# One level of Strassen's algorithm in the two 4096-by-4096 layers of token tiles 1 to 3, and a new order of the projections

## What was changed

In tiles 1 to 3 the large layers are computed by one level of Strassen's algorithm: the weight matrix is cut by even and odd groups of outputs and inputs, the tokens into two halves of 512, and two output groups take seven products of 16 matmuls. The first two pairs of outputs of layer h2 keep the plain form (NPLAIN). VectorE makes the sums of the inputs (X1, X3, X4, X6, X7), and puts the products together (`quarters`), with ScalarE copying two of them out of PSUM and applying Gelu. The sums of the weights are made by VectorE in tile 0, which stays plain, from the slabs in the ring, and go to DRAM in bf16 (30 steps of seven units of 128x2048); later tiles load units into a ring of five. In the first stage the order of transposes, projections, statistics and evictions is changed, ten x blocks are buffered in place of eight, wv comes in four parts, and the bias table's way through DRAM is spread between the stores of the batches.

```diff
 NRING = 4
+NUNIT = 5
+NPLAIN = 2
+UT = 32 + 16 * 7 + 4 * NPLAIN + (16 - NPLAIN) * 7 + 16
+STEPS = 16 + 16 - NPLAIN
...
+    cmbd = nc.dram_tensor("cmbd", [STEPS, 7, 128, 2048], BF16, kind="Internal")
...
+        P = sb("P", [128, 16 * TOK], BF16, 64 * KB)
+        X1, X3, X4, X6, X7 = [sb(n, [128, 16 * 512], BF16, (96 + 16 * i) * KB)
+                              for i, n in enumerate(("X1", "X3", "X4", "X6", "X7"))]
+        unit = [sb(f"unit{i}", [128, 2048], BF16, (176 + 4 * i) * KB) for i in range(NUNIT)]
...
+        MADE = [(0, c) for c in range(16)] + [(1, c) for c in range(NPLAIN, 16)]
...
+            for k, (layer, c) in enumerate(MADE):
+                n = 16 + 32 * layer + 2 * c
+                for e in range(2):
+                    sync.wait_ge(w_ld[(n + e) % NRING], 16 * ((n + e) // NRING + 1))
+                sync.dma_start(cmbd[k, 2, :, :], ring[(n + 1) % NRING][:, 2048:4096]).then_inc(pl_st[k % 2], 16)
+                sync.dma_start(cmbd[k, 3, :, :], ring[n % NRING][:, 0:2048]).then_inc(pl_st[k % 2], 16)
+                for i, j in enumerate((0, 1, 4, 5, 6)):
+                    sync.wait_ge(cmb, 5 * k + i + 1)
+                    sync.dma_start(cmbd[k, j, :, :], stg[(5 * k + i) % 6][:, :]).then_inc(
+                        cmb_st[(5 * k + i) % 6], 16)
...
+            def values(g):
+                if g >= 2:
+                    tensor.wait_ge(v_add, g - 1)
+                for ic in range(8):
+                    if g == 0 and ic % 2 == 0:
...
+                        ins = tensor.matmul(
+                            bank(2 * (g % 2) + dv),
+                            xnf[g // 4 % 2][:, ic * 512 + g % 4 * 128:ic * 512 + (g % 4 + 1) * 128],
+                            wvb[:, ic * 1024 + dv * 512:ic * 1024 + (dv + 1) * 512],
+                            start=(ic == 0), stop=(ic == 7))
+                ins.then_inc(v_mm, 1)
+
+            tensor.wait_ge(sid_ld, 16)
+            for g in range(4):
+                transposes(g)
+            qk(0)
+            for g in range(3):
+                values(g)
+            transposes(4)
+            transposes(5)
+            values(3)
+            transposes(6)
+            transposes(7)
+            for t8 in range(1, NT8):
+                g = 4 * t8
+                qk(t8)
+                if t8 <= 2:
+                    bias(t8 - 1)
+                values(g)
+                if t8 < NT8 - 1:
+                    transposes(g + 4)
+                values(g + 1)
+                if t8 < NT8 - 1:
...
+            def step(t, layer, c):
+
+                u0, no = u_step(t, layer, c), step_no(t, layer, c)
+                a = 7 * (c if layer == 0 else c - NPLAIN)
+                right = ((lambda k: P[:, k * 512:(k + 1) * 512], lambda k: P[:, (16 + k) * 512:(17 + k) * 512])
+                         if layer == 0 else
+                         (lambda k: H[:, 2 * k * TOK:2 * k * TOK + 512],
+                          lambda k: H[:, (2 * k + 1) * TOK + 512:(2 * k + 2) * TOK]))
...
+                for j in range(7):
...
+                        back, which = (a + j - 8) // 7, (a + j - 8) % 7
+                        no0 = step_no(t, layer, back if layer == 0 else back + NPLAIN)
+                        if which < 2:
+                            tensor.wait_ge(m_cp, 2 * no0 + which + 1)
+                        else:
+                            tensor.wait_ge(quad, 8 * no0 + (4, 6, 5, 7, 8)[which - 2])
+                    elif layer == 1:
...
+                        if c == 0 and j < 2:
+                            tensor.wait_ge(s1_mul, 32 * (t + 1) + 2 * k + 1 + j)
+                        elif c == 0 and j == 2:
+                            tensor.wait_ge(x_sum, 16 * t + k + 1)
+                        if layer == 1 and c == NPLAIN and j >= 2 and k == 0:
+                            tensor.wait_ge(x2_sum, 5 * t + j - 1)
+                        ins = tensor.matmul(
+                            bank((first_bank(t) + a + j) % 8), unit[(u0 + j) % NUNIT][:, k * 128:(k + 1) * 128],
+                            right[j](k), start=(k == 0), stop=(k == 15))
+                    ins.then_inc(u_done, 1)
+
...
+                    step(t, 0, c)
+
...
+                    if o == 0:
+                        tensor.wait_ge(m_cp, 2 * step_no(t, 0, 15) + 1)
...
+                        loaded(u)
+                        for k in range(16):
+                            if o == 0:
+                                tensor.wait_ge(gel_q, 4 * (STEPS * t + k) + 3 + e)
                             for th in range(2):
+                                at = (2 * k + e) * TOK + th * 512
                                 ins = tensor.matmul(
-                                    bank(2 * (hi % 4) + th), ring[n % NRING][:, kc * 128:(kc + 1) * 128],
-                                    hin[:, kc * TOK + th * 512:kc * TOK + (th + 1) * 512],
-                                    start=(kc == 0), stop=(kc == 31))
...
+            def quarters(t, layer, c):
+
+                no, u0 = step_no(t, layer, c), u_step(t, layer, c)
+                a = 7 * (c if layer == 0 else c - NPLAIN)
+                if no >= 1:
+                    scalar.wait_ge(gel_q, 4 * no)
+                for j, slot in ((0, 3), (1, 2)):
+                    scalar.wait_ge(u_done, u0 + j + 1)
+                    scalar.activation(ct[slot][:, :], bank((first_bank(t) + a + j) % 8), AF.Copy).then_inc(m_cp, 1)
+                for k, (e, th, slot, at) in enumerate(((1, 0, 0, 1), (0, 1, 1, 2), (0, 0, 2, 7), (1, 1, 3, 8))):
+                    o = 2 * c + e
+                    out = (H[:, o * TOK + th * 512:o * TOK + (th + 1) * 512] if layer == 0 else h2_at(o, th))
+                    scalar.wait_ge(quad, 8 * no + at)
+                    scalar.activation(out, ct[slot][:, :], AF.Gelu,
+                                      scale=scl[:, 64 + 32 * layer + o:65 + 32 * layer + o]).then_inc(gel_q, 1)
+
+            for tk in range(1, NTILE):
...
+            for k, (layer, c) in enumerate(MADE):
+                n = 16 + 32 * layer + 2 * c
+                for e in range(2):
+                    vector.wait_ge(w_ld[(n + e) % NRING], 16 * ((n + e) // NRING + 1))
+                top, low = ring[n % NRING], ring[(n + 1) % NRING]
+                a11, a12, a21, a22 = top[:, 0:2048], top[:, 2048:4096], low[:, 0:2048], low[:, 2048:4096]
+                for i, (p, q, op) in enumerate(((a21, a22, ALU.add), (a11, a12, ALU.add), (a11, a22, ALU.add),
+                                                (a12, a22, ALU.subtract), (a21, a11, ALU.subtract))):
+                    at = 5 * k + i
+                    if at >= 6:
+                        vector.wait_ge(cmb_st[at % 6], 16 * (at // 6))
+                    vector.tensor_tensor(stg[at % 6][:, :], p, q, op).then_inc(cmb, 1)
...
+            def sums(t, c):
+
+                b11, b22 = P[:, c * 512:(c + 1) * 512], P[:, (16 + c) * 512:(17 + c) * 512]
+                cols = slice(c * 512, (c + 1) * 512)
+                vector.wait_ge(s1_mul, 32 * (t + 1) + 2 * c + 2)
+                vector.tensor_tensor(X4[:, cols], b21[:, :], b11, ALU.subtract)
+                vector.tensor_tensor(X3[:, cols], b12[:, :], b22, ALU.subtract)
+                vector.tensor_tensor(X1[:, cols], b11, b22, ALU.add)
+                vector.tensor_tensor(X7[:, cols], b21[:, :], b22, ALU.add)
+                vector.tensor_tensor(X6[:, cols], b11, b12[:, :], ALU.add).then_inc(x_sum, 1)
...
+                vector.wait_ge(m_cp, 2 * no + 1)
+                free(0)
+                vector.tensor_tensor(ct[0][:, :], ct[3][:, :], m4, ALU.add).then_inc(quad, 1)
+                vector.wait_ge(u_done, u0 + 4)
+                vector.wait_ge(m_cp, 2 * no + 2)
+                free(1)
+                vector.tensor_tensor(ct[1][:, :], ct[2][:, :], m3, ALU.add).then_inc(quad, 1)
+                vector.wait_ge(u_done, u0 + 5)
+                vector.tensor_tensor(ct[2][:, :], m1, ct[2][:, :], ALU.subtract).then_inc(quad, 1)
+                vector.wait_ge(quad, 8 * no + 3)
+                vector.tensor_tensor(ct[2][:, :], ct[2][:, :], m4, ALU.add).then_inc(quad, 1)
+                vector.tensor_tensor(ct[3][:, :], m1, ct[3][:, :], ALU.subtract).then_inc(quad, 1)
+                vector.wait_ge(quad, 8 * no + 5)
+                vector.tensor_tensor(ct[3][:, :], ct[3][:, :], m3, ALU.add).then_inc(quad, 1)
+                vector.wait_ge(u_done, u0 + 6)
+                vector.wait_ge(quad, 8 * no + 4)
+                vector.tensor_tensor(ct[2][:, :], ct[2][:, :], m7, ALU.add).then_inc(quad, 1)
+                vector.wait_ge(u_done, u0 + 7)
+                vector.wait_ge(quad, 8 * no + 6)
...
+                for c in range(16):
+                    quarters(t, 0, c)
+
+                vector.wait_ge(u_done, ub(t) + 144)
+                for x, p, q, op in ((X4, (1, 0), (0, 0), ALU.subtract), (X3, (0, 1), (1, 1), ALU.subtract),
```

(274 more changed lines are left out.)

438 lines of the change are left out of this document (272 added, 166 removed).

## The computation

```python
xn = layernorm(x)                                    # per core: 4096 tokens x 1024
qk = silu(xn @ wqk + bqk); q, k = qk * gamma[i] + beta[i]
v  = silu(xn @ wv + bv)
sim = q @ k.T / S + rel_pos_bias
s  = where(causal, laplacian(sim), 0) @ v            # laplacian: by erf
h = silu(xn @ w1.T * s1) * (xn @ w2.T * s2)          # 1024 -> 4096
h = gelu(h @ h1.T * h1_s)                            # 4096 -> 4096
h = gelu(h @ h2.T * h2_s)                            # 4096 -> 4096
out = x + s * silu(h @ w3.T * w3_s)                  # 4096 -> 1024
```

## The kernel as it stood

| | us |
|---|---|
| runs, median (lowest to highest) | 5458.11 (5397.11 to 5963.97) |
| the profiled execution | 5396.14 |
| its span, slowest core | 5394.6 |
| TensorE busy | 5283.2 (98%) |
| VectorE busy | 509.1 (9%) |
| ScalarE busy | 661.7 (12%) |
| TensorE's share of the chain that ended last | 97% |

### One profiled run, no edit

The page is one execution under the profiler, slowest core; times in us unless marked ns, Lnnn a source line. Parts: engine busy times, 40 slices in busy tenths (PEclk is TensorE's granted clock), DMA queues, the critical chain, the costliest instruction groups (busy, mean ns, idle before and its releaser), DMA issues.

```text
span 5394.6 us, 55311 instructions; the slowest of 8 cores (5386.7 to 5394.6 us)
## 1 busy us (share of the span) xinstructions
PE 5283.2 (98%) x24566; PEld 2398.1 (44%) x24566; DVE 509.1 (9%) x740; ACT 661.7 (12%) x651; POOL 199.7 (4%) x374
## 2 busy tenths in 40 slices
PE   5799999999999999999999999999999999999999
PEld 2344444444444444444444444444444444444444
DVE  4452110000002110000002110000002110000002
ACT  3431110000001110000001110000001110000001
POOL 0000000000000000000000000000000000000000
PEclk9899999999999999999999999999999999999999
DMA  5322443444346443444346444443446444443445
GB/s 160 98 83 67 78 93 73 77 78 78 73 76 164 86 90 74 78 78 76 74 78 161 88 89 77 78 78 73 76 78 158 88 75 78 78 75 74 78 78 141
DMA packets 84505, 479.63 MB, mean 89 GB/s; under 512 B 10768, under 2 KB 10896, under 8 KB 38576
## 3 DMA queue, kind: packets, MB, share of 16 engines
q0 software_dynamic: 54656, 382.50, 37.9%
q1 hardware_dynamic: 29616, 93.58, 5.0%
HBM read 805.56 MB, written 43.26 MB: 157 GB/s over the span
## 4 chain that ended last, share of the span: by engine, by line
PE 97%; DMA 1%; DVE 1%; issue 0%; ACT 0%; POOL 0%; DVEq 0%; SPq 0%; ACTq 0%; POOLq 0%
PE ps L404 66%; PE ps L382 16%; PE ps L424 8%; PE ps L357 4%; PE ps L319 1%; PE ps L334 1%; DMA toepd<-bvd 0%; DMA xt<-x 0%; PE ps L304 0%; DVE bnst L523 0%; DMA xnd<-xnf 0%; PE ps L283 0%; ACT xnf L449 0%; DVE vtmp L588 0%; ACT xn L440 0%
## 5 line engine op out<-in xcount | busy, mean ns | idle before, releaser
L404 PE MATMUL ps<-hA,ring 128*128 128x512 bf16 x8192 | 1768.8, 379 | 0.0
L404 PE MATMUL ps<-hB,ring 128*128 128x512 bf16 x8192 | 1768.8, 379 | 0.0
L404 PEld LDWEIGHTS ps<-hA,ring 128*128 128x128 bf16 x8192 | 801.6, 98 | 966.5
L404 PEld LDWEIGHTS ps<-hB,ring 128*128 128x128 bf16 x8192 | 801.6, 98 | 966.5
L382 PE MATMUL ps<-xnT,ring 128*128 128x512 bf16 x4096 | 884.7, 379 | 1.8 <-DVE sstg L651 1.8
L382 PEld LDWEIGHTS ps<-xnT,ring 128*128 128x128 bf16 x4096 | 400.7, 98 | 485.3 <-issue 2.2
L424 PE MATMUL ps<-ring,hA 128*128 128x512 bf16 x2048 | 442.7, 379 | 0.0
L681 DVE TENSOR_TENSOR ot<-ps,w3bc 128x512 f32<-128x512 f32 x64 | 44.3, 692 | 3853.7 <-PE ps L424 3853.7
L713 POOL DMA_DIRECT2D ring<-wall x352 | 186.7, 531 | 4905.2 <-PE ps L404 3352.9
L511 ACT ACTIVATE hA<-ps,scl_sb 128x1024 bf16<-128x1024 f32 x128 | 142.6, 1114 | 1625.5 <-PE ps L404 1625.5
L511 ACT ACTIVATE hB<-ps,scl_sb 128x1024 bf16<-128x1024 f32 x128 | 142.6, 1114 | 1569.6 <-PE ps L404 1569.6
(11 more groups left out here) (51 smaller groups left out, 559.9 us busy)
## 6 DMA issues: line engine op xcount, KB each, us to landing
ring<-wall POOLq DMA_DIRECT2D x352, 1024.0 KB, 7.7
xt<-x SPq DMA_DIRECT2D x32, 512.0 KB, 4.2
sd<-sstg SPq DMA_DIRECT2D x32, 512.0 KB, 2.6
s_t<-sd SPq DMA_DIRECT2D x32, 512.0 KB, 5.6
x_t<-x SPq DMA_DIRECT2D x32, 512.0 KB, 8.2
out<-x_t SPq DMA_DIRECT2D x64, 256.0 KB, 4.2
xnd<-xnf POOLq DMA_DIRECT2D x8, 1024.0 KB, 5.8
xnT<-xnd SPq DMA_DIRECT2D x4, 2048.0 KB, 11.9
```

What stands on the lines that cost most here:

```text
L404: ins = tensor.matmul(bank(2 * (hi % 4) + th), ring[n % NRING][:, kc * 128:(kc + 1) * 128], hin[:, kc * TOK + th * 512:kc * TOK + (th + 1) ...
```

## On the chip

Faster: a run takes 6.8% less time than it did.

| | before | after |
|---|---|---|
| runs, median (lowest to highest), us | 5428.77 (5397.11 to 5963.97) | 5029.47 (5029.36 to 5230.51) |
| span of the profiled execution, us | 5394.6 | 5027.8 |
| spans of the eight cores, us | 5386.7 to 5394.6 | 5022.8 to 5027.8 |

The ratio of the times is 0.9317, with a 95% interval of 0.929 to 0.9344: about 369 us less; the two spans differ by 366.8 us. In some executions the cores of one die, or of both, get a lower clock and take longer; these are left out of every comparison here, and of an execution with one such die only the cores of the other are read.

The account below looks back on a forecast made before the run. The prediction took TensorE, running without a gap, to bound the two large layers. From 5396 us it took 311 for fewer matmuls and 45 for the first stage, and added 10 for stores and seams: 5050 us, between 5010 and 5110.

Parts of the forecast that it names:

- TensorE bound the large layers, so matmuls taken away are time taken away: Large layers, tiles 1 to 3: TensorE runs without a gap, so 1440 fewer matmuls at 0.216 us save 311 us.
- What is added falls beside TensorE: Strassen step of 24.2 us: VectorE's eight operations take 5.5 us, and PSUM banks come round with a product to spare.
- The input sums of h2 would take some 55 us, as long as the plain pairs cover: Layer h2: 20 sums of 2048 elements take some 55 us, as long as the plain pairs, each made before wanted.
- Units of weights land in time: Strassen layers: a weight unit must land every 3.46 us; its 128 packets of 4 KB need about 1.5 us.
- the strongest way to slower: Weight loads: software-queue packets cost 0.60 us whatever their size, a unit takes 4.8 us, kernel about 5900 us; slower given 0.03.
- 10 us against it, for stores in tile 0 and the seams: Tile 0, where stores of sums share the DMA engines, and seams between tiles: 10 us added to the time.
- The first stage gives back some 45 us: First stage: TensorE idles 50 us between 80 and 270 us; the new order gives back some 45 us.

## Review

### Why the prediction held, and which terms were off

The prediction was 5050 us (5010 to 5110); the kernel took 5029.5 us. **The main cause of the outcome is the count of matmuls**: with 1440 fewer in the two large layers the feed-forward part became 307.7 us shorter (4868.5 to 4560.8 us), and the new first stage brought the other 59.1 us.

The forecast's sum was 5396 - 311 (matmuls) - 45 (first stage) + 10 (stores in tile 0 and seams between tiles) = 5050 us. Measured in the same terms it is 307.7 and 59.1 us less and nothing added beyond that. The first stage gave 14 us more than was put, the 10 us were not needed, and the matmuls gave 3 us less: together, to 0.3 us, the 20.5 us between forecast and time.

**TensorE bound the large layers, so matmuls taken away are time taken away: right.** Forecast: 1440 x 0.216 = 311 us; measured 307.7. Two runs bear out that it is the count. With the old first stage put back under the new feed-forward part, that part took 4561.4 us, the same to 0.6 us. With four more pairs of outputs of the second large layer in the plain form in each of three tiles, 192 matmuls more, the kernel took 5071.44 us, 42.0 us more; 192 x 0.216 is 41.4 us. Of the 3 us that are missing, 1.1 are a wait for a weight unit at the start of tile 1. About 2 more are in the tail: 8.3 us from the last matmul's start to the end (5019.5 to 5027.8 us) for 6.4 us before (5388.2 to 5394.6 us).

**What is added falls beside TensorE: right.** The step's sums on VectorE were put at 8 x 0.69 us in 24.2 us. They measure 0.68 to 0.69 us each, and VectorE is busy for 89 us of the 387 us of such a layer, while TensorE is busy in all of it. No PSUM bank was waited for either: TensorE's waits in the feed-forward part are 1.8 us at its start, as before, and the 1.1 us.

**The input sums of h2 would take some 55 us, as long as the plain pairs cover: too high by a factor of more than two, harmless.** The sums of inputs for the second large layer were priced by operations on f32, 0.692 us for 512 elements. They are on bf16 in SBUF, and the 20 of 2048 elements took 22.8 us:

```profile
L1141 DVE TENSOR_TENSOR X<-H 128x2048 bf16<-128x2048 bf16 x20 | 22.8, 1222 | 0.0
```

(The trace's groups on VectorE between 2290 and 2350 us.) They ended at 2315.3 us, 31.5 us before the first product that follows them. The Trainium skill, VectorE: DVE Perf Modes, section "Mode 2×_1P — pack two bf16 into one 32-bit read", says that an operation on two tensors gives two results a cycle where all are 16-bit with unit step. The trace agrees: 2048 elements in bf16 took 1222 ns, and an f32 operation on two tensors (L885) 1225 ns for 1024. The short f32 operations of 512 cost 1.34 ns an element (688 / 512), and one with both inputs in SBUF (L1021) took 692 ns, so PSUM is not what makes them longer.

**Units of weights land in time: right, and with it the strongest way to slower fell.** A unit (128x2048) was put at about 1.5 us of the 16 DMA engines' time, from the hardware queue's packets. The strongest way to a slower kernel was a fixed 0.60 us for a packet of the software queue, which would have made a unit take 4.8 us for a product's 3.46 us and the kernel about 5900 us. The software queue (packets, MB, share of 16 engines) in the Strassen layer of tile 1 (1905 to 2292 us), in a stretch of the kernel after whose units are converted from f32 (1700 to 1880 us), and with the converted slabs of twice the size in the kernel before (830 to 1270 us):

```profile
q0 software_dynamic: 16022, 58.36, 48.0%
```

```profile
q0 software_dynamic: 3963, 14.40, 48.7%
```

```profile
q0 software_dynamic: 4608, 33.56, 41.0%
```

That is 0.48 x 16 x 387 / 16022 = 0.19 us a packet, then 0.35 us and 0.63 us by the same sum. So a packet's price was not fixed: it went with the size and with the conversion. With 144 packets counted for a unit, a unit of the Strassen layer took 0.19 x 144 / 16 = 1.7 us. The page of the kernel after, DMA issues (KB each, us from issue to landing):

```profile
unit<-cmbd POOLq DMA_DIRECT2D x630, 512.0 KB, 3.5
ring<-wall POOLq DMA_DIRECT2D x88, 1024.0 KB, 12.7
unit<-wall POOLq DMA_DIRECT2D x168, 512.0 KB, 5.6
cmbd<-stg SPq DMA_DIRECT2D x150, 512.0 KB, 15.3
```

A unit of weight sums lands in 3.5 us; with five buffers it has four products, some 14 us. The Trainium skill, DMA: Bandwidth & Descriptors, section "Anatomy of one DMA — SWDGE (gpsimd) path", gives a fit of 2.0 us plus bytes over 436 GB/s. By it a unit of 0.52 MB would land in 3.2 us, an estimate, and the trace, with 3.5, nearly agrees.

**10 us against it, for stores in tile 0 and the seams: not needed.** In tile 0 the stores took 15.3 us to land and the slabs 12.7 us (7.7 before), with the DMA engines busy for 91% of layer h1. TensorE did not wait once, because three slabs stand ahead of it and a slab serves 13.8 us. The seams cost the 1.1 us above, and the tail some 2 us.

**The first stage gives back some 45 us: mis-sized, it was 59.1.** The term was read from 50 us of idle time between 80 and 270 us alone, nearly all of which was to go, and so left out the start. The first value projection began at 32.9 us for 55.9 us, 23 us earlier; the chain of waits shows the first x block landing after 10.0 us for 24.1 us, in the new order of loads. The batches then gained the other 36 us, 9 us less than the term. That the forecast of this stage came out within 14 us is in part luck: one error was too high, the other left 23 us out.

```profile
L319 PE MATMUL ps<-wvb,xnf x512: 379/379/631, 55.9 to 257.3; 128*128 128x512 bf16 x171
```

```profile
L420 PE MATMUL ps<-wvb,xnf x512: 379/379/634, 32.9 to 198.1; 128*128 128x512 bf16 x171
```

(First and last start of the value projections, before and after.) Between these starts TensorE's waits fell from 51.9 to 19.2 us; they did not vanish. Before, and then after:

```profile
PE ps L304 <- ACT xnf L449: 48.2, 6, 8.1
PE ps L283 <- ACT xnf L449: 3.7, 1, 3.7
```

```profile
PE ps L386 <- ACT xn L681: 16.5, 8, 3.0
PE ps L399 <- ACT xnf L690: 2.7, 1, 2.7
```

What set the batches' pitch was an order on two queues. ScalarE normalised, in a batch's third block, the first block of the batch after next, for which VectorE made the inverse of the standard deviation only in the fourth; TensorE then stood idle for about 8 us (7.93 to 8.07) before six of the eight projections of queries and keys. (The wait of 9.03 us before the first stayed when this order was mended.) With only that order mended in the kernel before, the feed-forward part began 23.4 us earlier in the mean of the first four cores; with only the bias table moved back on GpSimd's queue, 3.3 us; with both, 28.3 us. On the same cores the batches of the changed kernel gained 34.1 us; the 6 us between belong to the rest of the new order, which was not run by itself. One wait was hidden behind another: on the slowest cores, ScalarE waited 8.7 us for the store of normalised blocks behind the table, and 18.0 us once the statistics came early. What of the earlier start belongs to which load was not run by itself either.

The idle time cost more than itself. The trace's order of time, projections of queries and keys, before and after (start, us, and the idle before it):

```profile
168.19 3.57 PE L304 MATMUL ps<-xnf,wqk_sb 128*128 128x512 bf16 x8 [8.04 <-ACT xnf L449]
```

```profile
164.77 1.89 PE L399 MATMUL ps<-xnf,wqk_sb 128*128 128x512 bf16 x8
```

After 8.04 us of idle the eight matmuls took 3.57 us, with a granted clock of 0.50 from 168.2 to 171.5 us, the lower of the clock's two levels (1.2 GHz); after the change they took 1.89 us at a granted clock of 1.00 from 164.8 to 166.6 us (2.4 GHz). That is 1.68 us a batch that no count of idle time shows. The changed kernel does not escape it altogether: the value projection just before, after 2.62 us of idle and eight short transposes, took 4.63 us for 3.62 us.

### What to carry to other kernels

Where one engine is busy without a gap and waits for nothing, less work on it is what helps, and here the gain was the count of instructions times their pitch; look then at whether the added sums, loads and buffers keep the new pace, each by a row of like kind (same type, same queue, same packet size). Where engines are in a loop of waits, count idle time from the first instruction, not from the steady part, and look on each queue for a step that stands ahead of what others wait for. A wait that seems cheap can be one that hides behind another.

### What was not expected of the hardware

- The sums on bf16 in SBUF ran at 0.60 ns an element, for 1.20 to 1.34 ns of f32 operations of the same engine (1225 ns for 1024, 688 ns for 512), over strided blocks of 512 too (1222 ns for 2048).
- DMA engines at 91% over 440 us, with 208 GB/s moved, did not hold up a stream of loads with a lead of three slabs; landing times rose from 7.7 to 12.7 us, and TensorE's waits stayed at zero.
- Some 8 us of idle were followed by a projection at the lower clock, seven times in the kernel before; after the change the later batches' eight matmuls took 1.89 us.
